# Moments of x ahead of the weight products, GpSimd for the products, VectorE for the sum of rows and for the last bias

## The edit

In the first stage x is loaded in four quarters, and VectorE takes the moments of each as it lands, ahead of all other work. The vectors a1 and a2 are loaded before W instead of after it. GpSimd makes the eight products of weights and vectors, and VectorE reduces them after its first cast. TensorE waits for wa only at the first projection. After each tile VectorE adds Wh to a running sum, and one matmul of ones with this sum replaces the sixteen. In the MLP stage b4 is loaded to all partitions and VectorE adds it to the output of the last layer, in an instruction of its own ahead of the addition to x; the bias matmul goes away.

```diff
--- before.py
+++ after.py
@@ -127,11 +127,11 @@
         hT = m.sb("hT", [P, 2, DT, P])
         Wall = m.sb("Wall", [P, DT, H, E])
         avec = m.sb("avec", [P, 2, H, E])
-        wa_prod = m.sb("wa_prod", [P, DT, H, E])
+        wa_prod = m.sb("wa_prod", [P, 2, DT, H, E])
         wa = m.sb("wa", [P, DT, 2 * H])
         sd_tile = m.sb("sd_tile", [P, 2, 2 * H])
         sT = m.sb("sT", [2 * H, N])
-        ones = m.sb("ones", [P, P])
+        ones, wh_sum = m.sb("ones", [P, P]), m.sb("wh_sum", [P, H * E])
         stats = m.sb("stats", [P, NT, 6])
         mv = m.sb("mv", [P, NT, 2])
         rstd = m.sb("rstd", [P, NT])
@@ -143,11 +143,12 @@
         sd_ps = m.ps("sd_ps", [P, 2 * H])
         sT_ps = m.ps("sT_ps", [2 * H, P])
 
-        names = ("x_in w_in consts cast_done tr_done at_ev a_dve var_ready std_ready ln_ready wa_ready h_ready hT_tr "
-                 "hT_ready wh_mm wh_ev sd_ev sT_tr sT_ev sT_out sum_mm mean_ev dmax_part dmax_all coef_in coef_out").split()
-        (x_in, w_in, consts, cast_done, tr_done, at_ev, a_dve, var_ready, std_ready, ln_ready, wa_ready, h_ready, hT_tr,
+        names = ("w_in consts cast_done tr_done at_ev a_dve var_ready std_ready ln_ready wa_ready h_ready hT_tr "
+                 "hT_ready wh_mm wh_ev sd_ev sT_tr sT_ev sT_out sum_mm mean_ev dmax_part dmax_all coef_in coef_out wa_mult summed").split()
+        (w_in, consts, cast_done, tr_done, at_ev, a_dve, var_ready, std_ready, ln_ready, wa_ready, h_ready, hT_tr,
          hT_ready, wh_mm, wh_ev, sd_ev, sT_tr, sT_ev, sT_out, sum_mm, mean_ev, dmax_part, dmax_all, coef_in,
-         coef_out) = (sem(n) for n in names)
+         coef_out, wa_mult, summed) = (sem(n) for n in names)
+        x_in = [sem(f"x_in{k}") for k in range(4)]
         adj_in = [sem("adj_in0"), sem("adj_in1")]
         rows_out = [sem("rows_out0"), sem("rows_out1")]
         block = m.block()
@@ -158,7 +159,9 @@
 
         @block.sync
         def _(sp):
-            sp.dma_start(xs[:], x_v).then_inc(x_in, 16)
+            for k in range(4):
+                quarter = slice(NT // 4 * k, NT // 4 * (k + 1))
+                sp.dma_start(xs[:, quarter], x_v[:, quarter]).then_inc(x_in[k], 16)
             for b in range(2):
                 sp.dma_start(adj_rows[:, b, :], adj_v[b]).then_inc(adj_in[b], 16)
                 sp.sem_inc(rows_out[b], 16)
@@ -186,6 +189,11 @@
                 own.did(nc.gpsimd.affine_select(out=t[:], in_=t[:], compare_op=ALU.not_equal, fill=1.0, base=0,
                                                 pattern=[[-1, P]], channel_multiplier=1))
             own.did(nc.gpsimd.memset(ones[:], 1.0))
+            own.did(nc.gpsimd.memset(wh_sum[:], 0.0))
+            pool.wait_ge(w_in, 16 * (DT + 2))
+            for k in range(2):
+                for c in range(DT):
+                    nc.gpsimd.tensor_tensor(wa_prod[:, k, c], Wall[:, c], avec[:, k], ALU.mult).then_inc(wa_mult, 1)
             pool.wait_ge(dmax_part, 1)
             nc.gpsimd.partition_all_reduce(keep["dmax"][:], keep["dmax_p"][:], P, RMAX).then_inc(dmax_all, 1)
 
@@ -193,10 +201,10 @@
         def _(act):
             act.sem_inc(at_ev, 2)
             act.sem_inc(wh_ev, 2)
+            for k, a in enumerate((a1, a2)):
+                act.dma_start(avec[:, k], a.rearrange("(o h) e -> o h e", o=1).to_broadcast([P, H, E])).then_inc(w_in, 16)
             for c in range(DT):
                 act.dma_start(Wall[:, c], W.rearrange("h (c p) e -> c p h e", p=P)[c]).then_inc(w_in, 16)
-            for k, a in enumerate((a1, a2)):
-                act.dma_start(avec[:, k], a.rearrange("(o h) e -> o h e", o=1).to_broadcast([P, H, E])).then_inc(w_in, 16)
             act.wait_ge(var_ready, 1)
             nc.scalar.activation(rstd[:], var[:], ACT.Sqrt).then_inc(std_ready, 1)
             act.wait_ge(ln_ready, 1)
@@ -233,17 +241,10 @@
             own = Steps(dve, a_dve)
             for s in (hT_ready, sd_ev, sT_ev):
                 dve.sem_inc(s, 1)
-            dve.wait_ge(w_in, 16 * (DT + 2))
-            for k in range(2):
-                for c in range(DT):
-                    own.did(nc.vector.tensor_tensor(wa_prod[:, c], Wall[:, c], avec[:, k], ALU.mult))
-                own.settle()
-                last = nc.vector.tensor_reduce(wa[:, :, k * H:(k + 1) * H], wa_prod[:], AX.X, ALU.add)
-                own.did(last)
-                own.settle()
-            dve.sem_inc(wa_ready, 1)
-            dve.wait_ge(x_in, 16)
+            dve.sem_inc(summed, 1)
             for t in range(NT):
+                if t % (NT // 4) == 0:
+                    dve.wait_ge(x_in[t // (NT // 4)], 16)
                 own.did(nc.vector.bn_stats(stats[:, t, :], xs[:, t, :]))
             own.settle()
             for t in range(NT):
@@ -289,6 +290,11 @@
                 dve.wait_ge(sT_tr, t + 3)
                 nc.vector.tensor_copy(sT[:, bass.ds(t * P, P)], sT_ps[:]).then_inc(sT_ev, 1)
 
+            def add_up(t):
+                dve.wait_ge(wh_ev, t + 3)
+                dve.wait_ge(summed, t + 1)
+                nc.vector.tensor_tensor(wh_sum[:], wh_sum[:], Wh[:, t, :], ALU.add).then_inc(summed, 1)
+
             def copies(i, more):
                 t = 2 * i
                 hT_out(t, 0)
@@ -296,12 +302,18 @@
                 sd_out(t, 0)
                 hT_out(t + 1, 1)
                 sT_out(t)
+                add_up(t)
                 if more:
                     cast(t + 2, 0)
                 sd_out(t + 1, 1)
                 sT_out(t + 1)
+                add_up(t + 1)
 
             cast(0, 0)
+            dve.wait_ge(wa_mult, 2 * DT)
+            for k in range(2):
+                nc.vector.tensor_reduce(wa[:, :, k * H:(k + 1) * H], wa_prod[:, k], AX.X, ALU.add).then_inc(wa_ready, 1)
+            dve.wait_ge(consts, 6)
             with dve.Fori(0, NT // 2 - 1) as i:
                 copies(i, True)
             copies(NT // 2 - 1, False)
@@ -330,8 +342,7 @@
             pe.sem_inc(tr_done, 4)
             for s in (hT_tr, wh_mm, sT_tr):
                 pe.sem_inc(s, 2)
-            pe.wait_ge(consts, 5)
-            pe.wait_ge(wa_ready, 1)
+            pe.wait_ge(consts, 6)
 
             def turn_adj(t, b, k):
                 pe.wait_ge(cast_done, t + 1)
@@ -351,6 +362,7 @@
                 pe.wait_ge(hT_ready, t + 2)
                 pe.wait_ge(wh_ev, t + 1)
                 pe.wait_ge(sd_ev, 2 * t + 1)
+                pe.wait_ge(wa_ready, 2)
                 for c in range(DT):
                     nc.tensor.matmul(wh_ps[b][:], hT[:, b, c, :], Wall[:, c].rearrange("p h e -> p (h e)"),
                                      start=(c == 0), stop=(c == DT - 1))
@@ -375,9 +387,8 @@
                 turn_s(2 * i + 1, 1)
 
             pe.wait_ge(wh_ev, NT + 2)
-            for t in range(NT):
-                last = nc.tensor.matmul(wh_ps[0][:], ones[:], Wh[:, t, :], start=(t == 0), stop=(t == NT - 1))
-            last.then_inc(sum_mm, 1)
+            pe.wait_ge(summed, NT + 1)
+            nc.tensor.matmul(wh_ps[0][:], ones[:], wh_sum[:], start=True, stop=True).then_inc(sum_mm, 1)
 
 
 def attention(nc, sem, dims, keep, dram):
@@ -643,10 +654,11 @@
         wT = {n: m.sb(f"T{n}", [P, c // P, r]) for n, (r, c) in shapes.items()}
         blocks = [(n, r, c) for n, s in shapes.items() for r in range(s[0] // P) for c in range(s[1] // P)]
         b1, b2, b3 = m.sb("b1", [P, F1 // P]), m.sb("b2", [P, F2 // P]), m.sb("b3", [P, F3 // P])
-        b4, one = m.sb("b4", [1, D]), m.sb("b4_one", [1, P])
+        b4 = m.sb("b4", [P, D])
         enc = m.sb("enc_in", [P, 2, H, C])
         empty, den = m.sb("empty", [P, 2, H]), m.sb("den", [P, 2, H])
         fill = m.sb("fill", [P, 2, H, E])
+        plus = fill[:].rearrange("p b h e -> p b (h e)")
         o, low, grown = (m.sb(n, [P, CH, H * E]) for n in ("o", "low", "grown"))
         encT = m.sb("encT", [P, EMB // P, CH * P])
         o1T, o2T, o3T = m.sb("o1T", [P, F1 // P, CH * P]), m.sb("o2T", [P, F2 // P, CH * P]), m.sb("o3T", [P, F3 // P, CH * P])
@@ -656,9 +668,9 @@
         m_ps = [m.ps(f"m_ps{i}", [P, CH * P]) for i in range(3)]
         f_ps = [m.ps(f"f_ps{i}", [P, D]) for i in range(2)]
         names = ("mx_in mw_in mb_in c_own low_ready exp_done o_ready tr_mm wt_mm wt_ev encT_ev l1_mm l2_mm l3_mm l4_mm l1_ev l2_ev "
-                 "l3_ev fin enc_used narrowed counted one_ready x_own var_ready rooted scaled x32_ready hi_done lo_done cut_done").split()
+                 "l3_ev fin enc_used narrowed counted biased x_own var_ready rooted scaled x32_ready hi_done lo_done cut_done").split()
         (mx_in, mw_in, mb_in, c_own, low_ready, exp_done, o_ready, tr_mm, wt_mm, wt_ev, encT_ev, l1_mm, l2_mm, l3_mm, l4_mm, l1_ev,
-         l2_ev, l3_ev, fin, enc_used, narrowed, counted, one_ready, x_own, var_ready, rooted, scaled, x32_ready, hi_done,
+         l2_ev, l3_ev, fin, enc_used, narrowed, counted, biased, x_own, var_ready, rooted, scaled, x32_ready, hi_done,
```

(16 more changed lines are left out.)

## The program it belongs to

```python
h = jnp.maximum(_layernorm(x, axis=-1), 0.0)
Wh = jnp.einsum('nf,hfd->hnd', h, W)              # 8 heads, 64 wide
e_src = jnp.einsum('hnd,hd->hn', Wh, a1)
e_dst = jnp.einsum('hnd,hd->hn', Wh, a2)
e = jax.nn.leaky_relu(e_src[:, :, None] + e_dst[:, None, :], ALPHA)
e = jnp.where(adj[None] > 0, e, NEG)
att = jax.nn.softmax(e, axis=-1)
enc = elu(att @ Wh)                                # heads side by side: 2048 x 512
out = jax.nn.relu(enc @ W1.T + b1)
out = jax.nn.relu(out @ W2.T + b2)
out = jax.nn.relu(out @ W3.T + b3)
x = x + out @ W4.T + b4
```

## Where the time went without the edit

| what | before |
|---|---|
| median of three runs | 2652.06 us (2643.71 to 2655.73) |
| the profiled execution's own time | 2654.13 us |
| its span in the profile | 2652.3 us |
| busy: PE, DVE, ACT, POOL | 1915.9, 1737.5, 1163.9, 138.4 us |
| mean granted TensorE clock | 0.871 |
| x, one load of 4096 KB, from issue to landing | 16.3 us |
| 0 to 20 us: busy PE, DVE, ACT | 0.00, 0.00, 0.00 us |
| 20 to 40 us: busy PE, DVE, ACT | 0.00, 13.59, 1.28 us |
| granted clock 740 to 760, 760 to 780, 780 to 800 us | 0.54, 0.77, 1.00 |

### One profiled run, no edit

One profiled execution on the slowest core, in us unless ns is written; L12 is line 12 of the kernel. 1 busy time (PEld: TensorE's weight loads), 2 busy tenths in 40 slices (PEclk: granted clock), 3 DMA queues, 4 the chain that ended last, 5 costly groups with the idle time before them and its releaser, 6 DMA issues. The chain is left out here.

```text
span 2652.3 us, 33733 instructions
## 1 busy us (share of the span) xinstructions
PE 1915.9 (72%) x12144; PEld 1158.8 (44%) x12144; DVE 1737.5 (66%) x4085; ACT 1163.9 (44%) x1442; POOL 138.4 (5%) x172
## 2 busy tenths in 40 slices
PE   2968888885886889988599975190734635079998
PEld 1648888884333344444344454150523312034443
DVE  4549899985543688861243369999999971932442
ACT  1549888985652235444222143361715331121220
POOL 0000000000000121111100011000000000200000
PEclk9989999997978899999899987595876867589999
DMA  5610111113110000000534212010000003400001
GB/s 176 251 73 25 24 28 24 24 28 116 48 40 30 21 23 22 21 20 21 179 129 142 90 30 47 1 23 6 16 11 8 19 4 116 159 16 0 1 1 64
DMA packets 90916, 137.78 MB, mean 52 GB/s; under 512 B 28825, under 2 KB 58393, under 8 KB 87578
## 3 DMA queue, kind: packets, MB, share of 16 engines
q1 hardware_dynamic: 75378, 108.89, 12.3%
q0 software_dynamic: 10960, 25.70, 3.7%
q10 hardware_dynamic: 4448, 1.57, 0.3%
HBM read 85.15 MB, written 50.99 MB: 51 GB/s over the span
## 5 line engine op out<-in xcount | busy, mean ns | idle before, releaser
L575 PE MATMUL acc<-VB,A 128*128 x2048 | 376.8, 254 | 75.7 <-DVE off L542 73.7
L575 PE MATMUL acc<-VB,off 128*128 x2048 | 375.1, 255 | 0.0
L450 ACT ACTIVATE step<-A,d_step 128x1024 bf16<-128x1024 f32 x256 | 274.8, 1141 | 36.8 <-DVE A L540 35.8
L1222 PE MATMUL xo_ps_s<-xs,yT_hi_s 128*128 128x512 f16 x1024 | 234.3, 388 | 19.0 <-ACT xo_s L1308 12.5
L575 PEld LDWEIGHTS acc<-VB,A 128*128 128x128 bf16 x2048 | 207.1, 101 | 92.7 <-issue 54.3
L1214 PE MATMUL ytr_s<-id_s,y_hi_s 128*128 128x128 f16 x512 | 40.5, 242 | 284.6 <-ACT y_hi_s L1292 284.6
L575 PEld LDWEIGHTS acc<-VB,off 128*128 128x128 bf16 x2048 | 203.4, 99 | 2.8
L1520 DVE SCALAR_TENSOR_TENSOR work_s<-AT,mid_i_s 128x2048 f16<-128x2048 f32 x84 | 192.8, 2345 | 0.0
L1052 PE MATMUL o_ps_l<-n_x,M 128*128 128x512 f16 x512 | 113.1, 385 | 106.7 <-ACTq L1058 106.7
L540 DVE TENSOR_TENSOR A<-step,AT 128x2048 bf16<-128x2048 bf16 x128 | 156.0, 1219 | 31.5 <-ACT step L450 31.5
L1214 PEld LDWEIGHTS ytr_s<-id_s,y_hi_s 128*128 128x128 f16 x512 | 36.2, 110 | 292.8 <-ACT y_hi_s L1292 289.1
(11 more groups left out here) (391 smaller groups left out, 3613.9 us busy)
## 6 DMA issues: line engine op xcount, KB each, us to landing
adj_rows<-in_adj SPq DMA_DIRECT2D x16, 1024.0 KB, 5.4
adj<-adj_rows SPq DMA_DIRECT2D x16, 512.0 KB, 2.9
A<-s_rows SPq DMA_DIRECT2D x8, 1024.0 KB, 7.0
AT<-adj POOLq DMA_DIRECT2D x16, 512.0 KB, 4.1
enc<-num SPq DMA_DIRECT2D x16, 260.0 KB, 4.4
enc_in<-enc SPq DMA_DIRECT2D x16, 260.0 KB, 2.6
A<-in_x SPq DMA_DIRECT2D x1, 4096.0 KB, 16.3
xs<-in_x SPq DMA_DIRECT2D x1, 4096.0 KB, 15.1
```

What stands on the lines that cost most here:

```text
L450: nc.scalar.activation(step[:, k % 2, e, :], s_bc[:, b, half * HALF:(half + 1) * HALF], ACT.Sigmoid, bias=keep["d_step"][:, bass.ds(h * NT ...
L575: return nc.tensor.matmul(acc[j][:, g, :], (on, off)[g][:, (2 * i + k) % SLOTS, e, bass.ts(j, P)], VB[:, h % 2, 4 * i + 2 * k + e, g].rear ...
L1222: nc.tensor.matmul(o_ps[:], yT_hi[:, t % 2, k, :], x[:, k, :], start=(k == 0 and s == 0), stop=False)
```

## A guess before measuring

The prediction saw VectorE's serial start and the mean's matmuls bounding the first stage, and TensorE, then VectorE, the layers. Gains of 8.5 + 11.5 - 1.5 + 6 = 24.5 us gave 2627.5, predicted as 2628 us, range 2613 to 2643.

## On the chip

The kernel now needs 1.1% less time.

| what | before | after |
|---|---|---|
| median | 2652.06 us (2641.66 to 2655.73, 5 runs) | 2624.64 us (2623.96 to 2628.08, 5 runs) |
| span of the profiled execution | 2652.3 us | 2626.3 us |
| mean granted TensorE clock | 0.871 | 0.868 |
| busy PE, DVE, POOL | 1915.9, 1737.5, 138.4 us | 1882.7, 1753.0, 147.7 us |

The ratio is 0.9891, with a 95% interval of 0.9867 to 0.9915: faster by 0.9 to 1.3%, about 1.1%.

A forecast was written before the change was run, and what follows sets the result against it.

The forecast's parts named there:

- The start: Start of the first stage: moments of x use the wait for the weights, hT near 42.6 instead of 51.05, 8.5 us gained.
- GpSimd's products lie on the path: First stage, after the weights land near 26 us: GpSimd needs 11.7 us for eight products, the row sums 4.6 more, before hT.
- The end: End of the first stage: one matmul of about 1.9 us replaces the mean's passes of 14.0 us; gain about 11.5 us.
- The 16 additions cost 1.5 us: First stage's loop: VectorE's additions, 0.69 us each, mostly fall into its waits for TensorE; 1.5 us charged.
- The layers: Layers: each of 16 tiles loses a bias matmul of about 1.0 us, VectorE becomes the limit; 6 of some 16 us counted.
- The rival: Layers or attention: clock falls for longer, costing about 25 us, giving 2652 us; chance of staying within 0.5% was 0.15.

## Afterwards

### Why the prediction was right in its number, and which of its steps were off

The prediction was 2628 us with a range of 2613 to 2643; the kernel took 2624.64 instead of 2652.06 us. **The main cause is that two serial pieces of the first stage went away.** In the traces 21.3 of the 26.0 us are gained before the attention stage loads its first row (172.15 to 150.81 us). Apart from each other, in kernels with only one of them, the new start gave 9.2 and the running sum 11.4 us at that point, 20.6 together, so the two add up to within 0.7 us. The layers add 7.4 us in this pair of traces; later stages, unchanged, give 4.0 back, the attention gains 1.3.

That the sum, 24.5 us, came so close to the 26.0 of the traces is partly luck, as its errors cancel: the first stage gave 2.8 us more than forecast, the layers 1.4 and the attention 1.3 more, and the later stages took 4.0.

1. *The start: 8.5 us from the moments moving into the wait for the weights; measured 9.6 at the first copy of hT, the transposed output of the layer norm with which the loop over the tiles begins, and 10.1 at the loop's end.* The mechanism held: 9.6 us of moments and 1.2 of their aggregation ran before W was there. In all, 15.1 us of VectorE's work stood between wa, the products' row sums, and that copy before (35.97 to 51.05 us: moments, small follow-ups, the first cast); they now run before the products are there; against that W landed 1.0 us later than before and the products took 4.8 us longer (9.81 against twice 2.50). Two terms were mis-sized against each other. W landed at 27.2 instead of the 26 us that I had put, 1.2 us against me. GpSimd's eight products took 9.81 us instead of the 11.7 that I scaled from a row of another stage (1465 ns each, where these took 1263).

2. *GpSimd's products lie on the path.* They do: VectorE idled 9.72 us for them. With the products back on VectorE, all else as changed, they took 4.90 us, the first copy of hT came at 36.50 instead of 41.44 us, and the attention began 4.7 us earlier. So the offload takes back a third of the 14.6 us that the reordering gives without it (51.05 to 36.50 us). The times alone don't separate the two kernels: the ratios are 0.9865 (0.9843 to 0.9887) and 0.9891 (0.9867 to 0.9915). The Trainium skill, page "GPSIMD Engine Reference", section 3.1, has GpSimd 1.96 times slower than VectorE in a two-input float32 addition of 2048 elements; the trace agrees, with 9.81 against 4.90 us, 2.0 times, for products of 512 elements.

3. *The end: 11.5 us from one matmul instead of 16.* The loop's end to the attention's first load shrank by 11.3 us. One matmul of the running sum took 1.76 us, behind a wait of 1.06 us for the last addition, where the 16 had taken 14.0.

4. *The 16 additions cost 1.5 us.* This step missed: from the first copy of sT, the last thing that the loop makes for a tile, to the last the loop took 93.57 us with all changes and 93.53 before, and 94.24 with the running sum alone, 0.7 more. The additions of 0.69 us run in VectorE's waits for TensorE's products, of which 1.15 to 2.39 us are left.

5. *The layers: 6 of some 16 us, since VectorE becomes the limit and the low parts block each chunk's first tiles.* The number came close (7.4), partly by luck: the same comparison with other traces gives 0 to 10.6 us. The blocking is there: in the changed kernel TensorE idles 3.09 us in the second chunk while VectorE does the low parts. The step failed where it gave the gain one fixed size, counted from a TensorE cycle of 2.96 us per tile, which is the cycle at 2.4 GHz. With the bias matmul the same stage took 189.5, 193.0, 182.5 and 192.9 us in four traces (mean 189.5), with the bias on VectorE 182.1, 182.6 and 182.6 us (mean 182.4); 7 us is the difference of the means.

   The old form's price depends on the clock that it meets. Where the last layer of a chunk meets 1.2 GHz, a tile costs 5.71 us with the bias matmul instead of 2.97. With the same instructions in the stage this happened in one chunk of the kernel before (189.5 us), in none in the kernel with the running sum alone (182.5), and in two chunks each in the kernels with the new start alone (193.0) and with the bias matmul put back (192.9).

   Where no last layer met 1.2 GHz, the old form lost nothing against the new one: 182.5 against 182.1 us. Cut by chunks (from the start of the first chunk's last layer, then at each later chunk's second layer) the changed kernel gains 3.0 us over it in the first chunk, where TensorE waits for nothing in the last layer, and loses 0.4, 1.1 and 1.3 us in the three others. In those TensorE idles 1.37 to 3.09 us for VectorE, and part of the matmuls of the last layer run at 1.2 GHz; in the fourth chunk eight of them take 6.55 us, at 2.4 GHz 3.70. So the new form meets the low clock too, in the same chunks in all its three traces.

   Putting the bias matmul back gave runs from 2622.22 to 2638.75 us, and the changed kernel's lie between 2623.96 and 2628.08. That the bias on VectorE narrows the spread is not shown by this: with the products back on VectorE as well, one of six runs took 2628.36 us, 12.7 above the lowest. With the bias left out altogether, so with VectorE's addition gone too, the ratio was 0.9922 (0.9892 to 0.9951), no faster than the changed kernel: in the first chunk, at full clock, the moments ended 1.8 us sooner, but the layers took 183.1 us. That VectorE's new addition takes back most of what TensorE saves is therefore not shown.

6. *The rival, a clock that falls for longer and eats the gain (2652 us).* It did not come: the mean granted clock was 0.871 before and 0.868 after. But the stages behind the layers, unchanged, gave back 4.0 us, which my sum had not. Of these 2.9 us are one load of a weight matrix that landed later; the timeline of the kernel before and, below it, of the changed one:

```profile
1307.61 1.91 ACT L2197 ACTIVATE AT<-AT 128x2048 f16<-128x2048 f32 x1 [1.00 <-DMA AT<-in_L_gnn_U]
```

```profile
1280.46 1.91 ACT L2209 ACTIVATE AT<-AT 128x2048 f16<-128x2048 f32 x1 [3.93 <-DMA AT<-in_L_gnn_U]
```

From the first matmul behind the layers to the first of the last stage this unchanged code took 1776.1 us before and 1779.7 after, and between 1772.9 and 1783.4 in the traces of the other kernels. So the 4 us are no effect of the change that these runs can show.

What stays open: the size of the layers' part in the times. Each of the three parts alone gave a ratio of 0.9941, 0.9939 and 0.995, together 45 us if one adds the medians' losses, more than all three at once (28.9 us by 0.9891). The intervals are wide enough for the 26 to 29 us (their least gains add up to 26), and the traces add up stage by stage, so I put it down to the spread of the kernel before; no run proves it.

### What to carry to other kernels

When an engine waits for a late load, move the work whose input lands early into that wait; then ask for each piece behind the load whether it should be on the faster engine, since with the wait still there an idle VectorE beats a helper that takes twice as long (4.90 against 9.81 us). A reduction over tiles at the end of a loop is cheaper as a running sum in an engine's idle slots: 14.0 us of TensorE became 1.76, and the additions cost 0.0 to 0.7 us. Time a stage in several executions before you price a change in it: here the same stage took 182.5 to 193.0 us.

### What the runs showed of the hardware

- TensorE's granted clock met the same instructions at different levels from one execution to the next. In the layers' second chunk TensorE idles 4.7 us for ScalarE, and the next matmuls run at 1.2 GHz for the most part (four in 3.36 to 3.78 us, at 2.4 GHz in 1.98). Whether the clock is back at 2.4 GHz for the last layer decides between 2.97 and 5.71 us per tile. The Trainium skill, page "TensorE: Matmul & The Clock Gate", Part 1, says that the window of the clock gate runs free, so the point at which the clock rises differs from run to run; the four traces of the same stage, with none, one and two slow chunks, fit it.
- A bias matmul with one row of weights (1 x 512, float32) is no cheap one: its two passes took 1.12 us at 2.4 GHz and 2.07 at 1.2, no less per pass than those of the layer with 128 rows (1.98 and 3.78 us for four).
- The queue of ScalarE took 18.34 us for the issue of the four loads of W before and 19.71 after, with the two loads of the vectors behind them before and ahead of them after. The products could start at 26.16 us before and at 27.20 after, so loading the vectors first bought nothing here; it was not run without the other changes of the start.
